# A metaformer block with routed experts on one core: six units of look-back, earlier slots, a written-out dispatch, the second bias on ScalarE, and filler products on TensorE

**Trace summary.** One profiled execution on the slowest core, in us unless ns is written; L12 is line 12 of the kernel. 1 busy time (PEld: TensorE's weight loads), 2 busy tenths in 40 slices (PEclk: granted clock), 3 DMA queues, 4 the chain that ended last, 5 costly groups with the idle time before them and its releaser, 6 DMA issues.

```text
span 386.0 us, 5108 instructions
## 1 busy us (share of the span) xinstructions
PE 247.6 (64%) x1516; PEld 180.5 (47%) x1516; DVE 252.0 (65%) x682; ACT 143.8 (37%) x270; POOL 227.4 (59%) x229
## 2 busy tenths in 40 slices
PE   8677676656674976543001899999995899700181
PEld 6565575555654775443000455555563465300160
DVE  4879778696969687846100149999985797950081
ACT  2463524426171615131000366666674376500000
POOL 0101777757777776777676137777777575757200
PEclk9786656666666556656555899999999899955586
DMA  7998020201900000000000698981000000000498
GB/s 198 418 408 335 25 84 23 81 17 36 223 17 15 13 15 12 14 17 13 12 15 12 86 137 131 144 137 38 18 24 27 18 25 17 27 17 23 152 367 361
DMA packets 60250, 36.20 MB, mean 94 GB/s; under 512 B 50187, under 2 KB 52812, under 8 KB 60226
## 3 DMA queue, kind: packets, MB, share of 16 engines
q1 hardware_dynamic: 50786, 25.71, 25.7%
q0 software_dynamic: 7104, 5.87, 5.3%
q10 hardware_dynamic: 2336, 4.33, 2.9%
HBM read 16.23 MB, written 21.20 MB: 97 GB/s over the span
## 4 chain that ended last, share of the span: by engine, by line
POOL 24%; issue 22%; DVE 20%; PE 15%; DMA 10%; ACT 4%; POOLq 2%; SPq 1%; ACTq 0%; DVEq 0%
POOL token_out L495 14%; POOL slot_rows L463 11%; DMA token_out<-ys_all,meta_all 5%; PE psD L1058 5%; DMA x_all<-token_out 3%; DVE squares L711 2%; DVE mix L829 2%; DVE mix L834 2%; PE psM L1012 2%; DVE rows L808 2%; DVE x L840 2%; DMA pix<-in_x_dram 1%; PE psT L1050 1%; ACT sq L581 1%; PE psC L979 1%
## 5 line engine op out<-in xcount | busy, mean ns | idle before, releaser
L463 POOL DMA_INDIRECT slot_rows<-rows,slots x128 | 128.0, 1000 | 65.4 <-issue 40.2
L495 POOL DMA_INDIRECT token_out<-ys_all,meta_all x94 | 97.2, 1034 | 52.7 <-issue 35.5
L1126 PE MATMUL psD<-hid,w_all 128*64 128x256 f32 (+1 forms) x328 | 44.2, 390 | 8.0 <-DVE with_b L910 6.3
L910 DVE TENSOR_TENSOR with_b<-psD,b_all 128x256 f32<-128x256 f32 (+1 forms) x41 | 17.1, 417 | 48.3 <-PE psD L1136 35.3
L711 DVE TENSOR_REDUCE squares<-sq 128x16 f32<-128x1024 f32 x16 | 19.4, 1215 | 26.9 <-ACT sq L581 26.2
L1058 PE MATMUL psD<-kc,x1T 128*128 128x128 f32 x128 | 27.9, 407 | 7.3 <-ACT x1T L574 6.6
L624 ACT COPY yT<-psD 128x256 f32<-128x256 f32 (+1 forms) x41 | 15.1, 368 | 45.8 <-PE psD L1126 45.8
L1126 PEld LDWEIGHTS psD<-hid,w_all 128*64 128x64 f32 x328 | 20.2, 136 | 22.9 <-ACT hid L614 10.9
L1058 PEld LDWEIGHTS psD<-kc,x1T 128*128 128x128 f32 x128 | 26.0, 310 | 10.1 <-ACT x1T L574 5.2
L614 ACT ACTIVATE hid<-psX,b_cols 128x512 f32<-128x512 f32 (+1 forms) x42 | 26.3, 682 | 1.4 <-PE psX L1113 1.4
L979 PE MATMUL psC<-kc,x_all 128*128 128x128 f32 x112 | 25.8, 424 | 0.0
(11 more groups left out here) (165 smaller groups left out, 506.3 us busy)
## 6 DMA issues: line engine op xcount, KB each, us to landing
slot_rows<-x_all SPq DMA_DIRECT2D x8, 660.0 KB, 8.0
x_all<-slot_rows SPq DMA_DIRECT2D x39, 128.0 KB
x_in<-in_x_dram SPq DMA_DIRECT2D x8, 512.0 KB, 4.1
token_out<-zero_row SPq DMA_DIRECT2D x8, 512.0 KB, 11.0
slot_rows<-rows,slots POOLq DMA_INDIRECT x128, 2.2
x_all<-token_out SPq DMA_DIRECT2D x4, 512.0 KB, 8.4
w_all<-in_L_ffn_w_dram SPq DMA_DIRECT2D x3, 512.0 KB, 9.6
token_out<-ys_all,meta_all POOLq DMA_INDIRECT x94, 2.2
```

The lines of the kernel that those rows point to most:

```text
L463: pool.indirect_dma_start(out=slot_rows, out_offset=bass.IndirectOffsetOnAxis(ap=slots[G.u][:, s:s + 1], axis=0), in_=rows[G.u][:, s, :], ...
L495: pool.indirect_dma_start(out=token_out, out_offset=bass.IndirectOffsetOnAxis(ap=ids[:, i, 1:2], axis=0), in_=ys[b][:, i, :], in_offset=No ...
L910: nc.vector.tensor_tensor(with_b2[:, 0:count, :], psD[:, 512 * w + 2 * P:512 * w + 2 * P + count * C].rearrange("p (i c) -> p i c", c=C), ...
L1126: last = nc.tensor.matmul(psD[a * C:(a + 1) * C, 512 * w:512 * w + tiles // 2 * P], w2_all[:, e, half, :], hid[w][:, half, a, 0:tiles // 2 ...
```

**Old kernel.**

| what | value |
|---|---|
| median of three runs | 390.41 us (386.84 to 390.53) |
| the profiled execution: its own time, its span | 387.79 us, 386.0 us |
| busy: PE, DVE, ACT, POOL | 247.6, 252.0, 143.8, 227.4 us |
| granted clock of TensorE, 60 to 100, 100 to 140, 140 to 180 us | 0.66, 0.63, 0.63 |
| granted clock, 220 to 300 us | 1.00 |
| the eight filler products (L966) at 210.49 us | 3.60 us |
| TensorE between the product sf (L1019) and the counts (L996), turn at 113 us | 113.67 to 117.17 us |
| row sends L463, tile sends L495 | 128 and 94 |
| first and last tile send begin | 220.97 and 359.36 us, 0.98 us each |
| parts of token_out loaded and out | from 362 to 386 us |

**Task.**

```python
x = x + conv(_ln_c(x))            # gate of a channel: sigmoid(cf @ W.T + b); gate of a pixel from the channel mean
t = tokens(x)                     # (16384, 64)
h = _ln_t(t)
probs = softmax(h @ gate_w + gate_b)
idx, prb = argmax(probs), max(probs)
pos = running count of the tokens of the same expert - 1
kept = pos < C
buf[idx, pos] = h                 # dropped where not kept
hmid = relu(buf @ w1[e] + b1[e])
ybuf = hmid @ w2[e] + b2[e]
y = nan_to_num(ybuf[idx, pos] * (prb * kept), posinf=1e4, neginf=-1e4)
out = from_tokens(t + y)
```

**Modification.**

- LAG, the distance at which GpSimd waits for earlier sends to land, goes from two units to six; the ring stays at twelve buffers. The wait for y_done moves into the sending of tiles, so that a unit without tiles does not wait for it.
- In every turn the positions (place_rows) come ahead of the mixing; before, that held for turns 1 and 2 only.
- GpSimd's dispatch of the eight groups is written out without a loop.
- b2 is loaded with b1, turned into columns, and added by ScalarE as it copies yT; VectorE then scales straight from psD and has five instead of six operations on a unit.
- From turn 2 on TensorE has ten filler products (128x512, bf16, result unused) ahead of the counts and eight ahead of the wait for x1.
- The last four loads of token_out also wait for TensorE's last transposes of slots.

```diff
@@ -35,7 +35,7 @@
 NU = ST // UT
 YG = 8
 SIDE = 32
-LAG = 2
+LAG = 6
 RING = 12
 
 
...
@@ -295,7 +292,7 @@
 
 
         N_CONST = 2 * 16
-        N_WEIGHTS = 6 * 16
+        N_WEIGHTS = 8 * 16
         N_SETUP = 4
         FIRST_STEPS = 8
         TURN_STEPS = 25
@@ -367,7 +364,9 @@
             sp.dma_start(gb8[:], gate_b.partition_broadcast(P)).then_inc(weights_in, 16)
             sp.dma_start(cw[:], conv_w).then_inc(weights_in, 16)
             sp.dma_start(cb[:], conv_b.rearrange("(a n) -> a n", a=1)).then_inc(weights_in, 16)
-            sp.dma_start(b1_rows[:], b1.rearrange("e (h f) -> (e h) f", h=2)).then_inc(weights_in, 16)
+            sp.dma_start(b_rows[0:2 * E, :], b1.rearrange("e (h f) -> (e h) f", h=2)).then_inc(weights_in, 16)
+            for a in range(2):
+                sp.dma_start(b_rows[2 * E:, a * C:(a + 1) * C], b2).then_inc(weights_in, 16)
             sp.wait_ge(gw_zero, 1)
             for h in range(2):
                 sp.dma_start(gw[h * C:(h + 1) * C, h * E:(h + 1) * E], gate_w).then_inc(weights_in, 16)
...
@@ -425,7 +422,11 @@
 
 
             sp.wait_ge(y_free, len(UNITS))
-            for b in range(YG):
+            for b in range(YG // 2):
+                load_y(b, b)
+
+            sp.wait_ge(step_mm, slots_turned(len(UNITS) - 1))
+            for b in range(YG // 2, YG):
                 load_y(b, b)
             for b in range(YG):
                 sp.wait_ge(stored[b], NG // YG * 16)
@@ -465,7 +466,8 @@
                         in_=rows[G.u][:, s, :], in_offset=None,
                         bounds_check=last_slot, oob_is_err=False).then_inc(rows_out[G.u], 16)
 
-            each_turn(pool, dispatch)
+            for g in range(NG):
+                dispatch(Turn(0, g + 1))
 
             nc.gpsimd.memset(pool_mark[:], 0.0).then_inc(all_sent, 1)
 
...
@@ -487,10 +489,10 @@
                 e, at, count = UNITS[n]
                 b = n % RING
                 ids = meta_all[:, e, at:at + count, :].bitcast(u32)
-                pool.wait_ge(y_done, n + 1)
-                start(scattering)
 
                 def scatter(tiles):
+                    pool.wait_ge(y_done, n + 1)
+                    start(scattering)
                     for i in tiles:
                         pool.indirect_dma_start(
                             out=token_out, out_offset=bass.IndirectOffsetOnAxis(ap=ids[:, i, 1:2], axis=0),
...
@@ -614,14 +616,15 @@
                     last = nc.scalar.activation(
                         hid[w][:, half, :, 0:tiles // 2 * P],
                         (psX, psC)[w][:].rearrange("p (a h n) -> p h a n", a=2, h=2)[:, half, :, 0:tiles // 2 * P],
-                        ACT.Relu, bias=b1_cols[:, 2 * e + half:2 * e + half + 1])
+                        ACT.Relu, bias=b_cols[:, 2 * e + half:2 * e + half + 1])
                 last.then_inc(hid_done, 1)
 
             def take_y(n):
 
                 (e, at, tiles), w = UNITS[n], n % 2
                 act.wait_ge(step_mm, y_made(n))
-                nc.scalar.copy(yT[w][:, 0:tiles // 2 * P], psD[:, 512 * w:512 * w + tiles // 2 * P]).then_inc(yT_done, 1)
+                nc.scalar.activation(yT[w][:, 0:tiles // 2 * P], psD[:, 512 * w:512 * w + tiles // 2 * P], ACT.Identity,
+                                     bias=b_cols[:, 2 * E + e:2 * E + e + 1]).then_inc(yT_done, 1)
 
             take_turned(0)
             relu(0)
...
@@ -863,7 +866,6 @@
                     nc.vector.scalar_tensor_tensor(slots[u][:], slot_f[:], float(E * CAP - 1), over[:], ALU.add,
                                                    ALU.add).then_inc(slots_done, 1)
 
-                first = isinstance(i, int) and i in (1, 2)
                 if T.front:
                     normalise()
                 if T.back:
@@ -874,12 +876,9 @@
                     choose()
                     number()
                     fill_rows()
-                if first:
                     place_rows()
                 if T.front:
                     mix_in()
-                if T.back and not first:
-                    place_rows()
                 if T.front:
                     add_x()
                 if T.ahead:
...
@@ -908,13 +905,10 @@
                 dve.wait_ge(step_mm, y_turned(n))
                 dve.wait_ge(meta_loaded[e], 16 * loads_of(n))
                 nc.vector.tensor_tensor(
-                    with_b2[:, 0:count, :],
+                    ys[b][:, 0:count, :],
                     psD[:, 512 * w + 2 * P:512 * w + 2 * P + count * C].rearrange("p (i c) -> p i c", c=C),
-                    b2_all[:, e:e + 1, :].to_broadcast([P, count, C]), ALU.add).then_inc(y_read, 1)
+                    meta_all[:, e, tiles, 0:1].to_broadcast([P, count, C]), ALU.mult).then_inc(y_read, 1)
                 dve.wait_ge(y_read, n + 1)
-                st.wait(st.done(nc.vector.tensor_tensor(
-                    ys[b][:, 0:count, :], with_b2[:, 0:count, :],
-                    meta_all[:, e, tiles, 0:1].to_broadcast([P, count, C]), ALU.mult)))
 
             def guard(n, st):
 
@@ -932,7 +926,7 @@
                                           edge[:, tiles, :].rearrange(flat)).then_inc(y_done, 1)
 
             for n in range(len(UNITS)):
-                st = Steps(A_STEPS + 3 * n)
+                st = Steps(A_STEPS + 2 * n)
                 scaled(n, st)
                 guard(n, st)
 
...
@@ -1033,6 +1027,8 @@
                                                 cf_diag[:, at, :].rearrange("k b c -> k (b c)"), start=True, stop=True)
                     last.then_inc(cf_mm, 1)
                 if T.back:
+                    if T.front and not (isinstance(i, int) and i < 2):
+                        keep_busy(psX, 10)
                     sum_counts()
                 if T.ahead:
                     for half in range(2):
@@ -1044,6 +1040,9 @@
                 if T.front:
                     last.then_inc(x_ready, 1)
 
+                    if not (isinstance(i, int) and i < 2):
+                        pe.wait_ge(rows_done, i)
+                        keep_busy(psD, 8)
                     pe.wait_ge(x1_done, i + 1)
                     wait_past(pe, base_read, i)
                     for t in range(TT):
...
```

More of the change, by code:

```diff
@@ L104, in build @@
         ncb = sb("ncb", [C, 1])
-        b2_all = sb("b2_all", [P, E, C])
         w1_all = sb("w1_all", [P, E, F])
         w2_all = sb("w2_all", [P, E, 2, C])
-        b1_rows = sb("b1_rows", [2 * E, P])
-        b1_cols = sb("b1_cols", [P, 2 * E])
+        b_rows = sb("b_rows", [3 * E, P])
+        b_cols = sb("b_cols", [P, 3 * E])
         ident_b = sb("ident_b", [P, P], bf16)
@@ L181, in build @@
         yT = [sb(f"yT{i}", [P, 2 * P]) for i in range(2)]
-        with_b2 = sb("with_b2", [P, UT, C])
         bad = sb("bad", [P, UT, C])
@@ L225, in build @@
         weights_in = sem("weights_in")
-        b2_in = sem("b2_in")
         setup_mm = sem("setup_mm")
@@ L394, in _ @@
                              zero_row[:]).then_inc(token_init, 16)
-            sp.dma_start(b2_all[:].rearrange("p e c -> p (e c)"),
-                         b2.rearrange("e c -> (e c)").partition_broadcast(P)).then_inc(b2_in, 16)
             with sp.Fori(1, NG // 2 - 1) as k:
@@ L595, in _ @@
             nc.scalar.copy(cgw[:], psM[:, 0:2 * E]).then_inc(setup_done, 1)
-            nc.scalar.copy(b1_cols[:], psM[:, 256:256 + 2 * E]).then_inc(setup_done, 1)
+            nc.scalar.copy(b_cols[:], psM[:, 256:256 + 3 * E]).then_inc(setup_done, 1)
             act.wait_ge(z_mm, 1)
@@ L898, in _ @@
             nc.vector.tensor_copy(counts_held[:], carry[:]).then_inc(counts_ready, 1)
-            dve.wait_ge(b2_in, 16)
             def scaled(n, st):
@@ L1076, in _ @@
             nc.tensor.matmul(psM[0:C, 128:129], cb[:], ones[0:1, 0:1], start=True, stop=True).then_inc(setup_mm, 1)
-            nc.tensor.transpose(psM[:, 256:256 + 2 * E], b1_rows[:], ident[0:2 * E, 0:2 * E]).then_inc(setup_mm, 1)
+            nc.tensor.transpose(psM[:, 256:256 + 3 * E], b_rows[:], ident[0:3 * E, 0:3 * E]).then_inc(setup_mm, 1)
             pe.wait_ge(pix_step, PIX_STEPS)
```

**Outcome.** New time over old: 0.9636, so faster.

The changed kernel takes 375.63 us (median of 10 runs, 371.72 to 381.8) against 389.23 us (10 runs, 386.15 to 394.83) before: ratio 0.9636, 95% interval 0.9588 to 0.9684, so faster by 3.6%. Its profiled execution took 374.58 us, with a span of 372.8 us.

The account below looks back on a forecast made before the run. The prediction took GpSimd to bound both stages, by row sends and then by tile scatters. It summed -4 us (first stage) and -6 us (expert stage) to -10 us, from a median of 390.41 to 380 us, range 374 to 386.

Parts of the forecast that it names:

- 6 us, not 8: Expert stage: shrinking three GpSimd pauses saves 8 us, but VectorE, four units less ahead, finishes near 352, leaving 6 us.
- near 355 instead of 360.3: End of the expert stage: the last scatters end near 355 us instead of 360.3, following VectorE's later last unit.
- GpSimd sets the pace, not the turns: First stage: GpSimd's 128 row sends at 1.28 us need 164.3 of 173.3 us; the change takes 4 us off.
- the waits of 3.06 and 1.76 us: First stage: GpSimd's two waits for slots; both go with slots computed some 3 us earlier in a turn.
- The fillers bring nothing more: Turns: fillers raise TensorE's clock and may shorten a 21 us turn by 2 us, but GpSimd's 20.5 us a group holds.
- The way to a slower kernel: Turns: ten low-clock fillers outlast TensorE's free 3.5 us, turns grow over 1 us, time 392 us; chance of slower 0.04.
- The written-out dispatch: GpSimd's dispatch, first stage: removes loop steps of about 0.2 us a turn, may add pauses for new code.
- The bias on ScalarE: Expert stage: moving the bias to ScalarE costs nothing there.

**Why the prediction was right, and where it missed.**

**The outcome.** The forecast was 380 us, 374 to 386, faster by over 1%; measured were 375.63 us against 389.23 before. Direction and range held; the gain was 13.6 us where 10 were forecast.

**The main cause is the longer look-back.** GpSimd's tile sends set the end of the expert stage. After the sends of each unit (up to four tiles of one expert) GpSimd waits until the sends of an earlier unit have landed. With a look-back of two units, wherever three or four units without tiles followed one with tiles, its sequencer waited for the landing of a send that it had only just handed over; its queue ran dry, and it stood still for 2.92, 3.18 and 3.20 us. With six units each of these is 0.30 us. The look-back of six put into the kernel before, with the two waits that moved along with it, gave a ratio of 0.9715 (0.9685 to 0.9744), 11 us of the 14 by the medians and 8.9 us by the trace; with the look-back alone put back to two in the changed kernel it took 382.13 us (0.9817, 0.9751 to 0.9882), 7 us more by the ratios, and pauses of 2.49, 3.24 and 2.95 us came back.

**The step that failed in the expert stage: "6 us, not 8".** The forecast took 2 us off because a ring of twelve buffers with six held back lets VectorE run four units less ahead: it would finish at 352 us instead of 343.1, and the last sends would be late. The stage gained the full 8.5 us, and VectorE finished at 333.0 us. With the look-back alone changed, and so the same first stage, it finished at 340.3 us. The step took a smaller lead for a later end. Before the change each unit with tiles in the last round lay ready 15.4 to 17.8 us before it was sent; with six held back it was still 10.6 to 12.9 us (9.2 to 11.6 us with the look-back alone changed). The buffers came free as early as that because VectorE is tied to GpSimd's sequencer and not to its engine, and by the profile's start times the sequencer was twelve sends, some 15 us, ahead. Even a look-back of nine cost nothing in the times (0.9620, 0.9582 to 0.9658), though it left only 1.1 us of lead at the last round. The forecast's arithmetic does not close either: its last sends "near 355 instead of 360.3" are 5 us less, where its sum has 10 for the two stages, and its 2.65 us a unit were 2.72 in the trace. The Trainium skill, "Advanced Engine Details and Errata", section "Engine Queue Depths", gives GpSimd a queue of 8; the traces with look-backs of six and nine show twelve sends between handing over and start, and the measurement decides.

**The step that failed in the first stage: "GpSimd sets the pace, not the turns".** The size held: 4 us were forecast, and the row sends ended 4.9 us earlier, at 205.4 instead of 210.3 us. The premise was wrong for the kernel before. There every group from the second to the seventh began 0.82 to 0.83 us after VectorE had its slots (the row addresses) ready, so the turns, 20.8 to 24.2 us between slots, set the pace at all six borders and cost 5.2 us. The forecast saw the waits of 3.06 and 1.76 us and took the pauses of 0.47 to 0.51 us for steps of the loop. After the change no group waits, the slots come every 20.5 us from the third to the seventh group, and there GpSimd's own pace sets the stage. Both named waits went, but not both by the early slots: with the positions put back behind the mixing only one came back, of 1.81 us at the third group; the row sends took 170.5 instead of 167.2 us, and the ratio was 0.9720 (0.9690 to 0.9751).

**"The fillers bring nothing more": not borne out.** The lead of the slots over GpSimd is only 1.3 to 1.7 us, of which 0.82 us is the least a start takes, so the length of a turn still counts. Without the fillers the clock fell from 0.79 to 0.83 back to 0.63 to 0.66, turns grew from 20.5 to over 21 us, GpSimd waited 1.14 us once, and the row sends took 171.8 instead of 167.2 us. In the times it was 0.35% (0.9671 against 0.9636), 1.4 us, within the intervals, so how much the fillers bring stays open between nothing and some 4 us. The rows show the clock go with the work on TensorE: with 31.4 instead of 25.8 us of products in 40 us the granted clock was 0.83 instead of 0.63. The Trainium skill, "TensorE: Matmul & The Clock Gate", section "Part 1: The HAM clock gate", says that the array's clock is set by how busy the array has been; the trace agrees.

**The way to a slower kernel.** It was that ten fillers at the low clock outlast TensorE's free time before the counts, and each turn grows by over 1 us. The fillers did take 4.01 us. In the changed kernel's trace the counts were delayed by 0.2 us only, and the sixteen products behind them took 2.03 instead of 3.42 us. It was closer than that trace shows: with only the dispatch loop put back, the fillers held the counts up by 1.5 and 1.8 us in two turns, and those turns lasted 22.1 and 22.2 us; shorter ones of 20.5 and 19.1 us followed, GpSimd waited 1.03 us once, and the time did not suffer (0.9639).

**The written-out dispatch.** About 0.2 us a turn was forecast for the loop. With the loop put back the ratio was 0.9639 against 0.9636, and the pauses between groups stayed at 0.30 to 0.31 us from the third group on: there was no such cost.

**The bias on ScalarE.** It was forecast to cost nothing on the path, and no cost shows there. It is no gain either: ScalarE's copy of yT grew from 368 to 468 ns and lies in the cycle down product, yT, hid, down product, so that a unit takes 2.81 us where it took 2.72. VectorE's saved operation only gave it idle time. GpSimd's sends are slower still, which hides it: the stretch of tile sends took 129.9 us with the bias on ScalarE and 129.5 us in the kernel before with the look-back of six. No run changes the bias alone.

**The rest of the sum.** The first tile send came 9.5 instead of 10.7 us after the row sends; part of it is that the first unit's eight products took 0.71 us instead of 1.22. The opening and the end were 1.2 and 1.3 us longer. Among the eight traces of this study the way to the first tile send varies from 9.5 to 11.8 us and the end from 26.1 to 27.9 us, whatever was changed, so these terms are not put down to the change.

**What to carry to other kernels.**

A wait for "the send of n-k has landed" is cheap only while something else stands in the queue; where items can be empty, k should exceed the longest run of empty ones (here six against runs of up to four; two, six and nine were tried), or the queue drains at each such run. To judge how far a ring may be tied up, ask where the sequencer is and not where the engine is. Where one engine paces a stage, making another faster pays only up to the lead that its results have; measure that lead before spending on it, and take off the time that a start needs even when it waits (here 0.82 us). A short pause that the profile calls issue can be a wait: compare when the input was ready.

**What the runs showed of the hardware.**

- By the profile's start times GpSimd's sequencer hands indirect sends over twelve ahead of the one that the engine starts (four times in a row in the trace with a look-back of nine, once in that of the changed kernel), about 15 us at 1.28 us a send. A run of three to four skipped units adds nothing to the 0.30 us between sends as long as that queue is not empty.
- A group of row sends that waits for VectorE's slots begins 0.82 to 0.83 us after they end (six groups of the kernel before).
- Single row sends take 1.2 to 2.0 us instead of 0.98: without the fillers the first send of each of five groups (1.38 to 1.83 us), with late slots three sends inside groups (1.81 to 1.98 us). The cause was not tried.
- The first row send comes at 37.0 to 37.1 us in five of the eight traces, which have a granted clock of 0.79 to 0.83 between 20 and 40 us, and at 37.7, 38.3 and 38.7 us in three, which have 0.69, 0.72 and 0.74. Kernels with the same opening are on both sides (38.28 us with the change as it is, 37.11 with its look-back of two), so the two added loads of b2 are not the cause; the clock of the opening differs from execution to execution.
